# Attention in a fused layer: the fp16 halves of queries and keys are split by GpSimd before the transpose, and turned together

### What does this kernel compute?

```python
def attn_b(x, wqkv, wo, q_norm_w, k_norm_w):      # x: (8, 512, 128), already normed
    q, k, v = jnp.split(jnp.einsum('btc,oc->bto', x, wqkv), 3, axis=-1)
    q, k, v = (t.reshape(B, T, 16, 64).transpose(0, 2, 1, 3) for t in (q, k, v))
    q, k = rope(rmsnorm(q, q_norm_w)), rope(rmsnorm(k, k_norm_w))
    attn = jnp.einsum('bhtd,bhsd->bhts', q, k) * 64 ** -0.5
    attn = jax.nn.softmax(jnp.where(causal, attn, -jnp.inf), axis=-1)
    out = jnp.einsum('bhts,bhsd->bhtd', attn, v).transpose(0, 2, 1, 3).reshape(B, T, 1024)
    return jnp.einsum('bte,ce->btc', out, wo)
```

### Which lines change?

GpSimd now makes both halves in token order, before the transpose, with three operations a tile instead of one: scaled tile rounded to fp16 into `halves`, the same scaling in float32, and their difference as fp16. It waits for its own result between them, and `halves` has room for two tiles, so that a tile waits for the transposes of the tile two before it. TensorE turns eight fp16 blocks a tile instead of four float32 ones, both halves into one bank read as fp16, and ScalarE copies the bank out in one operation of 128x1024 fp16. VectorE's subtraction is gone, and the next event waits for ScalarE's copy alone.

```diff
@@ -1144,10 +1144,9 @@
         rb = sb("rb", [P, 2, W])
         sqb = sb("sqb", [P, 2, W])
         ss = sb("ss", [P, 2 * T4, HH])
-        kTh = sb("kTh", [P, 2, HH // 2, L], F16)
-        kTl = sb("kTl", [P, 2, HH // 2, L], F16)
-        qTh = sb("qTh", [P, 2, HH // 2, L], F16)
-        qTl = sb("qTl", [P, 2, HH // 2, L], F16)
+        kT = sb("kT", [P, 2, 2, HH // 2, L], F16)
+        qT = sb("qT", [P, 2, 2, HH // 2, L], F16)
+        halves = sb("halves", [P, 2, 2, W], F16)
         nmx = sb("nmx", [P, 4])
         rs = sb("rs", [P, 2, 2, T4])
         Pm = sb("Pm", [P, 4, L])
@@ -1168,8 +1167,9 @@
         add_done = signal("add_done", 8)
         rope_done = signal("rope_done", 8)
         tr_ps = signal("tr_ps", 8)
+        turned_out = signal("turned_out", 8)
+        scaled = signal("scaled", 8)
         hi_done = signal("hi_done", 8)
-        lo_done = signal("lo_done", 8)
 
         s_ps = signal("s_ps", UNITS)
         max_done = signal("max_done", UNITS)
@@ -1231,7 +1231,14 @@
                 pool.wait_ge(inv_done.sem, inv_done.at(st))
                 for n in range(len(KQ)):
                     a3 = ra[:, n].rearrange("p (h c) -> p h c", c=DH)
-                    nc.gpsimd.tensor_tensor(a3, a3, ss[:, n].unsqueeze(2).broadcast_to([P, HH, DH]), ALU.mult).then_inc(rope_done.sem, 1)
+                    rms = ss[:, n].unsqueeze(2).broadcast_to([P, HH, DH])
+                    if n >= 2:
+                        pool.wait_ge(tr_ps.sem, tr_ps.at(st, n - 1))
+                    nc.gpsimd.tensor_tensor(halves[:, n % 2, 0].rearrange("p (h c) -> p h c", c=DH), a3, rms, ALU.mult).then_inc(hi_done.sem, 1)
+                    pool.wait_ge(hi_done.sem, hi_done.at(st, n + 1))
+                    nc.gpsimd.tensor_tensor(a3, a3, rms, ALU.mult).then_inc(scaled.sem, 1)
+                    pool.wait_ge(scaled.sem, scaled.at(st, n + 1))
+                    nc.gpsimd.tensor_tensor(halves[:, n % 2, 1], ra[:, n], halves[:, n % 2, 0], ALU.subtract).then_inc(rope_done.sem, 1)
 
             rope(0)
             with pool.Fori(0, B - 1) as it:
@@ -1256,10 +1263,9 @@
                     nc.scalar.activation(V[:, g, n], Q_BANK[:], ACT.Copy).then_inc(v_done.sem, 1)
                 else:
                     act.wait_ge(tr_ps.sem, tr_ps.at(st, n + 1))
-                    src = Q_BANK[:].rearrange("p (a t) -> p a t", t=P)
+                    src = Q_BANK[:].bitcast(F16).rearrange("p (w a t) -> p w a t", w=2, t=P)
                     t, m = KQ[n]
-                    ts = slice(t * P, t * P + P)
-                    nc.scalar.activation((kTh if m == "k" else qTh)[:, g, :, ts], src, ACT.Copy).then_inc(hi_done.sem, 1)
+                    nc.scalar.activation((kT if m == "k" else qT)[:, g, :, :, t * P:t * P + P], src, ACT.Copy).then_inc(turned_out.sem, 1)
 
             def root(st):
                 act.wait_ge(ss_done.sem, ss_done.at(st))
@@ -1319,7 +1325,7 @@
         def _(dve):
             def event(st, g, e):
                 kind, n = EVENTS[e]
-                if kind == "v":
+                if kind != "p":
                     return
                 t, m = KQ[n]
                 if kind == "p":
@@ -1333,12 +1339,6 @@
                         dve.wait_ge(add_done.sem, add_done.at(st, n - 1))
                     nc.vector.tensor_tensor(r4[:, :, 0], b4[:, :, 1], tab[:, 1:2, 0:32].broadcast_to([P, HH, 32]), ALU.mult)
                     nc.vector.tensor_tensor(r4[:, :, 1], b4[:, :, 0], tab[:, 1:2, 32:64].broadcast_to([P, HH, 32]), ALU.mult).then_inc(rot_done.sem, 1)
-                else:
-                    dve.wait_ge(hi_done.sem, hi_done.at(st, n + 1))
-                    src = Q_BANK[:].rearrange("p (a t) -> p a t", t=P)
-                    ts = slice(t * P, t * P + P)
-                    hi, lo = (kTh, kTl) if m == "k" else (qTh, qTl)
-                    nc.vector.tensor_tensor(lo[:, g, :, ts], src, hi[:, g, :, ts], ALU.subtract).then_inc(lo_done.sem, 1)
 
             def sums(st, e):
                 kind, n = EVENTS[e]
@@ -1427,11 +1427,12 @@
                     elif before == "v":
                         pe.wait_ge(v_done.sem, v_done.at(st, b + 1))
                     else:
-                        pe.wait_ge(lo_done.sem, lo_done.at(st, b + 1))
+                        pe.wait_ge(turned_out.sem, turned_out.at(st, b + 1))
                 if kind == "t":
                     pe.wait_ge(rope_done.sem, rope_done.at(st, n + 1))
-                    for a in range(HH // 2):
-                        last = nc.tensor.transpose(Q_BANK[:, a * P:(a + 1) * P], ra[:, n, a * P:(a + 1) * P], ident[:])
+                    for w in range(2):
+                        for a in range(HH // 2):
+                            last = nc.tensor.transpose(Q_BANK[:].bitcast(F16)[:, w * W + a * P:w * W + (a + 1) * P], halves[:, n % 2, w, a * P:(a + 1) * P], K["identh"][:])
                     last.then_inc(tr_ps.sem, 1)
                 else:
                     t, m = KQ[n] if kind == "p" else (n, "v")
@@ -1447,11 +1448,11 @@
                     pe.wait_ge(p_done.sem, p_done.at(it, u - 1))
                 heads = [(bank(u + a), slice(DH * a, DH * a + DH)) for a in range(2)]
                 for dst, q in heads:
-                    nc.tensor.matmul(dst[:, 0:w], qTh[q, half, n, ts], kTh[q, half, n, 0:w], start=True, stop=False)
+                    nc.tensor.matmul(dst[:, 0:w], qT[q, half, 0, n, ts], kT[q, half, 0, n, 0:w], start=True, stop=False)
                 for dst, q in heads:
-                    nc.tensor.matmul(dst[:, 0:w], qTl[q, half, n, ts], kTh[q, half, n, 0:w], start=False, stop=False)
+                    nc.tensor.matmul(dst[:, 0:w], qT[q, half, 1, n, ts], kT[q, half, 0, n, 0:w], start=False, stop=False)
                 for dst, q in heads:
-                    nc.tensor.matmul(dst[:, 0:w], qTh[q, half, n, ts], kTl[q, half, n, 0:w], start=False, stop=True)
+                    nc.tensor.matmul(dst[:, 0:w], qT[q, half, 0, n, ts], kT[q, half, 1, n, 0:w], start=False, stop=True)
                 for dst, q in heads:
                     nc.tensor.matmul(dst[:, w - P:w], K["identb"][:], K["maskb"][:], start=False, stop=True, skip_group_check=True).then_inc(s_ps.sem, 1)
 
@@ -1494,7 +1495,7 @@
                     live = u < UNITS or more
                     if u % HALF == 0 and live:
 
-                        pe.wait_ge(lo_done.sem, lo_done.at(it * 2 + u // HALF))
+                        pe.wait_ge(turned_out.sem, turned_out.at(it * 2 + u // HALF))
                         pe.wait_ge(v_done.sem, v_done.at(it * 2 + u // HALF))
                     if u % 2 == 0 and live:
                         scores(it, u)
@@ -1558,8 +1559,8 @@
                 delta_phase(nc, d, keep, S_in)
             scan_phase(nc, d, keep, S_in, gate)
         names = loaded(dict(bias=[P, H], cbT=[H, H], wqkvT=[H, 3 * HA * DH], woT=[P, HA // 2, H], rope=[P, 2, T4, 2, DH]), ctx)
-        for n in ("identb", "maskb"):
-            keep[n] = ctx.enter_context(nc.sbuf_tensor(n, [P, P], BF16))
+        for n, dt in dict(identb=BF16, maskb=BF16, identh=F16).items():
+            keep[n] = ctx.enter_context(nc.sbuf_tensor(n, [P, P], dt))
         with ExitStack() as own:
             names += loaded(dict(b1=[P, 2], b2=[P, 16], w1x=[H, MH], w1s=[32, MH], w2=[P, 2, 16], wo_a=[H, H],
                                  scb=[P, H], onorm=[H, 1], rtemp=[P, 16], mask=[P, P], nw=[P, 2, 2, DH]), own)
@@ -1613,6 +1614,7 @@
             q_table = K["rope"][:, 1].rearrange("p t w c -> p (t w c)")
             chain(nc.vector.tensor_scalar(q_table, q_table, DH ** -0.5, None, ALU.mult))
             chain(nc.vector.tensor_copy(K["identb"][:], K["ident"][:]))
+            chain(nc.vector.tensor_copy(K["identh"][:], K["ident"][:]))
             chain(nc.vector.tensor_copy(K["maskb"][:], K["mask"][:]))
```

### What does the profiler show before the change?

How to read it: one execution, slowest core, us unless ns; L and a number is a source line. 1 busy time by engine, 2 the same in 40 slices (tenths; PEclk the granted TensorE clock), 3 DMA queues, 4 the chain that set the end, 5 groups by cost and what they waited for, 6 DMA issues and landing times. The chain is left out here.

```text
span 1914.1 us, 45801 instructions
## 1 busy us (share of the span) xinstructions
PE 1475.3 (77%) x17224; PEld 1088.8 (57%) x17224; DVE 1160.1 (61%) x2960; ACT 789.3 (41%) x1877; POOL 387.1 (20%) x329
## 2 busy tenths in 40 slices
PE   6787785488253254579989989989999899899995
PEld 3565654477133133146667666666666666676674
DVE  1535454322648847366777667767767767776765
ACT  1222220011232323146655655655566556556652
POOL 0000000110023231322332232223123222312302
PEclk8888877555666666579999999999999999999997
DMA  1000000112200000000000000000000000000001
GB/s 43 22 3 11 12 2 13 36 37 69 69 1 1 1 0 0 0 1 1 2 3 2 1 2 2 2 2 1 3 1 1 2 1 2 2 2 1 1 2 45
DMA packets 30672, 19.28 MB, mean 10 GB/s; under 512 B 18624, under 2 KB 28768, under 8 KB 30304
## 3 DMA queue, kind: packets, MB, share of 16 engines
q1 hardware_dynamic: 26304, 13.99, 2.9%
q10 hardware_dynamic: 4128, 2.10, 0.4%
HBM read 12.15 MB, written 2.10 MB: 7 GB/s over the span
## 5 line engine op out<-in xcount | busy, mean ns | idle before, releaser
L1476 PEld LDWEIGHTS aps<-fs_tok,PTs 128*128 128x128 f32 x2560 | 344.3, 194 | 158.8 <-issue 66.4
L1476 PE MATMUL aps<-fs_tok,PTs 128*128 128x64 f32 x2560 | 358.5, 272 | 37.2 <-ACT PTs L1278 16.5
L1303 ACT ACTIVATE Pm<-aps,nmx 128x128 f32<-128x128 f32 (+3 forms) x512 | 269.3, 526 | 193.2 <-DVE nmx L1387 192.9
L1387 DVE TENSOR_REDUCE nmx<-aps 128x1 f32<-128x128 f32 (+3 forms) x512 | 244.8, 479 | 114.7 <-PE aps L1456 114.5
L1229 POOL TENSOR_TENSOR fl_tok<-fl_tok,rb 128x512 f32<-128x512 f32 x128 | 162.7, 1271 | 714.7 <-DVE rb L1335 714.7
L1439 PE MATMUL aps<-wqkvT,azT 128*128 128x512 f32 x384 | 219.3, 655 | 22.3 <-DVE rb L1335 16.6
L1464 PE MATMUL aps<-ident,Pm 128*128 128x128 f32 x1280 | 228.9, 277 | 0.0
L1357 DVE COPY PTs<-aps 128x128 f32<-128x128 f32 (+2 forms) x384 | 158.5, 413 | 18.1 <-PE aps L1464 17.7
L1464 PEld LDWEIGHTS aps<-ident,Pm 128*128 128x128 f32 x1280 | 153.3, 153 | 0.5 <-issue 0.5
L1330 DVE TENSOR_TENSOR fl_tok<-aps,rope 128x512 f32<-128x512 f32 x128 | 87.9, 687 | 97.3 <-ACT sqb L1253 97.3
L1234 POOL TENSOR_TENSOR fl_tok<-fl_tok,ss 128x512 f32<-128x512 f32 x128 | 128.7, 1042 | 60.6 <-DVE ss L1350 60.6
(11 more groups left out here) (229 smaller groups left out, 2359.0 us busy)
## 6 DMA issues: line engine op xcount, KB each, us to landing
band<-in_fir_z SPq DMA_DIRECT2D x8, 512.0 KB, 4.6
out_x<-v_tok ACTq DMA_DIRECT2D x2, 1024.0 KB, 5.1
wqkvT<-in_wqkvT SPq DMA_DIRECT2D x1, 1536.0 KB, 6.8
v_tok<-in_x SPq DMA_DIRECT2D x2, 512.0 KB, 4.2
fs_tok<-in_x SPq DMA_DIRECT2D x2, 512.0 KB, 4.9
x_all<-vrev SPq DMA_DIRECT2D x4, 256.0 KB, 3.1
x_all<-vrev SPq DMA_DIRECT2D x4, 192.0 KB, 3.5
woT<-in_woT SPq DMA_DIRECT2D x1, 512.0 KB, 7.5
```

The costliest lines, as they stand in the source:

```text
L1303: nc.scalar.activation(Pm[:, u % 4, 0:w], bank(u)[:, 0:w], ACT.Exp, bias=nmx[:, u % 4:u % 4 + 1], accum_out=rs[:, g % 2, a, i:i + 1]).then ...
L1387: nc.vector.tensor_reduce(nmx[:, u % 4:u % 4 + 1], bank(u)[:, 0:w], AX.X, ALU.max, negate=True).then_inc(max_done.sem, 1)
L1476: last = nc.tensor.matmul(O_BANK[g % 2][:, d0:d0 + DH], PT_[:, u % 4, j * P:(j + 1) * P], V[:, g // T4 % 2, j, c0:c0 + DH], start=j == 0, ...
```

### What were the times without the change?

| | before |
|---|---|
| median of three runs | 1913.41 us (1912.73 to 1914.05) |
| the profiled execution, its own time | 1916.2 us |
| its span | 1914.1 us, 45801 instructions |
| PE / PE weight load busy | 1475.3 us (77%) / 1088.8 us (57%) |
| VectorE (DVE) busy | 1160.1 us (61%) |
| ScalarE (ACT) busy | 789.3 us (41%) |
| GpSimd (POOL) busy | 387.1 us (20%) |

### What was predicted before the run?

TensorE was taken to bound the kernel where the change acts, waiting for GpSimd: 1913.4 + 40 (15 stages) + 4 (first stage) - 6 (other gaps) gave about 1951 us, range 1895 to 1985.

### What happened to the run time?

The changed kernel takes 1967.37 us, the median of four runs (1965.92 to 1975.95), against 1913.07 us before (1911.37 to 1914.05). It is slower by some 54 us. Its profiled execution took 1966.24 us, with a span of 1964.4 us, 50.3 us more than that of before. The part ahead of the attention's first scaling on GpSimd, which the change leaves alone but for one small copy that makes the fp16 identity, took 794.0 us in it and 798.3 us in the profile of before; from there to the end it is 1170.4 against 1115.8 us, 54.6 us more.

A forecast was written before the change was run, and what follows sets the result against it.

The forecast's parts named there:

- GpSimd's pace: In each stage, GpSimd's three operations a tile take 28.0 us for eight tiles against 25.3 us available, so TensorE waits.
- The durations: Per tile on GpSimd: two operations of 1.04 us and a 1.27 us subtraction, 3.35 us; ScalarE's copy about 1.0 us.
- 2.7 us a stage: Growth of each stage from TensorE waiting for GpSimd's last tiles; over 15 stages beside units, 40 us.
- The first stage: Stage with nothing beside it: GpSimd's 28 us less four v products, against eight turns of some 2.1 us, about 4 us more.
- The 6 us taken back from other gaps: TensorE's gaps for other reasons vanish inside the new waits for GpSimd, which may take back some 6 us.
- The way to the other side: GpSimd's operations take about 1.0 us or less, and subtraction waits, about 2 us in 16 stages, return: 1885 us; faster 0.16.

### Why the prediction had the right side and too small a size

The prediction said slower, 1951 us within 1895 to 1985, with 0.80 on that side. The time was 1967.37 us, in the range: 54 us more than before where 38 us had been forecast. (A stage, below, is the making of queries and keys for one half of the heads; there are 16, and 15 of them run beside the attention's other work.)

**The main cause is GpSimd's pace, and the prediction had it.** It said that three operations for each of eight tiles, which can't start before the inverse root mean squares, take about 28.0 us, longer than the 25.3 us in which the kernel before reached its last transpose, and that TensorE, in the order of its program, has to wait. With GpSimd's three operations, their waits and their buffer of two tiles put alone into the kernel before, nothing else changed, it took 1967.61 us, a ratio of 1.0265 against 1.0263 for the full change. With one of the three operations, the float32 scaling, left out of the changed kernel it took 1912.91 us, a ratio of 0.9973 (0.9941 to 1.0004). In the kernel after, the last transposes of a stage each start behind GpSimd's subtraction (TensorE's idle time ahead of them: 0.60, 0.74 and 0.56 us), and the last comes 28.87 us behind the first scaling. Over the 14 full stages beside other work whose length can be read from the starts of the scalings, the stages grew by 46.6 us in sum; the way from the first scaling to the last transpose grew by 44.4 us of that (402.3 against 358.0 us). So the loss is made there. It isn't made by VectorE: its operations took as long as before (682 ns a 128x512 reduction in both kernels).

**The durations.** Two scalings at 1.04 us were measured at 1.04. The subtraction, put at 1.27 us, took 1.16 us, and the operations follow each other at 1.12 us although each waits for the one ahead: 3.36 us a tile, 26.9 us for eight, where 28.0 us had been forecast. ScalarE's copy, put at about 1.0 us, took 1.02; eight fp16 blocks took 0.61 us on TensorE, four float32 ones 0.60.

**The step that was mis-sized: 2.7 us a stage.** The prediction took the stage's growth as GpSimd's chain less the place it had, 28.0 - 25.3 us. The chain was put 1.1 us too long; with that alone set right the step gives 1.6 us, and with room for eight tiles in `halves`, where GpSimd never waits for a transpose, the last transpose did come 1.7 us later than before (27.0 against 25.3). Yet the stage grew by 3.3 us on average (46.6 / 14). The sum has no term for a wait of GpSimd inside its chain, and that is what was missing: the small buffer together with the clock. That the two errors partly cancel, and bring the forecast within some 16 us of the time, is luck. `halves` holds two tiles, so that the third can't be begun before the first is turned; the last tile's transpose is then tied to the first transpose, 21.0 us behind it (28.87 - 7.83 in the stage shown, 27.21 - 6.19 in the one with the clock held), and not to the root mean squares. When the first transpose comes on time, at 6.2 us, this costs next to nothing: last transpose at 27.2 us, 1.9 us later than before. But in 14 of 15 stages TensorE's granted clock was low just ahead of it (0.50 between 3 and 5 us behind the first scaling, the lower of its levels of 1.2 and 2.4 GHz, and 1.00 there in the stage left), the first transpose came at 7.8 us, and GpSimd waited 1.77 us idle in the stage shown: last transpose at 28.85 us. With room for eight tiles the last transpose came at 27.0 us in both kinds of stages, and the kernel took 1942.67 us. Of the 44.4 us, 11 more stages with a late start (13 of the 14, against 2, in one profiled execution each) at 1.64 us make 18 us, and the other 26 us, 1.9 us in each stage, are GpSimd's pace. The Trainium skill, "TensorE: Matmul & The Clock Gate", Part 1, says that the array runs at one of two levels, half and full, by how busy it has been recently; the trace agrees as far as two products of 512 columns took 1.91 us in such a stretch and 1.02 us outside it.

**The first stage** was forecast at 4 us more; from its first scaling to that of the next it went from 66.48 to 69.82 us, 3.3 us. Its pace before had been put at some 2.1 us a turn; the transposes followed each other at 2.53 us. **The 6 us taken back from other gaps** didn't show: TensorE's waits for the exponentials stayed (21.0 us before, 20.8 after), and those for ScalarE's copy of the probabilities grew from 16.5 to 23.8 us.

**The way to the other side** supposed that GpSimd keeps pace and that the waits for VectorE's subtraction come back as a gain of about 2 us in each of 16 stages, for 1885 us (32 us less would be 1881). With the float32 scaling left out GpSimd kept pace (last transpose at 25.1 us), and the kernel took 1912.91 and, a second time, 1910.45 us: the gain is a few microseconds at most. The waits for the subtraction, 23.3 us of TensorE's idle time, were replaced by 10.5 us for ScalarE's copy, which is 0.42 us longer, and by 7.3 us behind the probabilities that ScalarE copies later for it. A copy of 512 columns instead of 1024, which leaves out the low halves, took most of those back (4.1 and 16.5 us were left of 10.5 and 23.8), and a stage of the shorter kind with the clock held shrank from 64.66 to 63.38 us; but 11 of 15 stages then had the low clock at their start, and the kernel took 1908.50 us, not told apart from 1910.45. What makes the clock fall in one kernel and hold in another, after stretches in which TensorE was equally busy (1.09 and 1.33 of 2 us in all stages before and after the change), is left open, and with it why 14 stages after the change had it and 2 before.

### What carries over to other kernels?

Work moved to an engine with a busy share of 20% is not free: count its work from the moment at which it may begin to the moment at which its last piece is wanted (here 26.9 us in a place of 25.3), and not against the span. Where the ring buffer behind it is short, its chain is tied to the consumer's first use, so a late first use moves the last one; room for the whole burst took 24.7 us of the 54 back here. And when one wait is removed by making another engine's operation longer, look at what that engine does next for the same consumer (7.3 us here). Compare two profiles from the first instruction that the change can reach: eight profiles here spent 794 to 811 us on the same work ahead of it.

### What did the runs show of the hardware?

- GpSimd's operations on 128x512 cost by their operands: 1.27 us for two full float32 inputs, 1.16 us with one input and the output in fp16, and 1.04 us where one input is a broadcast of 8 values a row, whether it writes float32 or fp16. VectorE adds a PSUM bank to a float32 tile of the same size in 0.67 us, in the kernel before. The Trainium skill, "GPSIMD Engine Reference", section 4.1, puts elementwise operations of two inputs at about twice VectorE's time; the full float32 addition agrees (1.27 against 0.67 us), the scaling less so (1.04 us).
- An operation of GpSimd that waits for the one ahead of it costs little more than one that doesn't: 1.12 us from start to start, against 1.00 us for independent scalings, eight in 8.04 us.
- Four float32 transposes of 128x128 take TensorE 0.60 us, eight fp16 ones 0.61 us. ScalarE's copy of a PSUM bank takes 0.60 us for 512 float32 columns and 1.02 us for 1024 fp16 ones.
- TensorE's clock fell to 0.50 at the same place in 2 of 15 stages before and in 14 of 15 after the change, worth 1.6 us each time, though the engine had been equally busy in the 4 us ahead. The other kernels had it in 2, 4, 8, 11, 11 and 12 stages; 2 and 4 are two executions of the same kernel.
